# Attention in groups of sixteen key tiles, a score bank lent inside a group, and another order at the end of attention

**Profile.** One profiled execution on the slowest core, in us unless ns is written; L12 is line 12 of the kernel. 1 busy time (PEld: TensorE's weight loads), 2 busy tenths in 40 slices (PEclk: granted clock), 3 DMA queues, 4 the chain that ended last, 5 costly groups with the idle time before them and its releaser, 6 DMA issues. The chain is left out here.

```text
span 2699.7 us, 45334 instructions
## 1 busy us (share of the span) xinstructions
PE 2569.3 (95%) x12700; PEld 1493.7 (55%) x12700; DVE 1939.3 (72%) x3789; ACT 1884.6 (70%) x3323; POOL 406.6 (15%) x1356
## 2 busy tenths in 40 slices
PE   6999999999999999999999999999999999999978
PEld 3555465554755456554565545655466554665536
DVE  4887488865888568884788837888378883788725
ACT  3477866778567785777767777677866778667766
POOL 0022200221012210122001220012200222002220
PEclk9899999999999999999999999999999999999989
DMA  3000301003110031001210012100211002110001
GB/s 103 23 22 23 90 30 43 28 15 90 43 32 27 24 80 52 28 22 31 79 54 22 26 36 72 50 23 25 62 52 45 28 19 81 40 47 22 23 7 47
DMA packets 140956, 112.31 MB, mean 42 GB/s; under 512 B 9546, under 2 KB 135466, under 8 KB 140810
## 3 DMA queue, kind: packets, MB, share of 16 engines
q1 hardware_dynamic: 140810, 110.35, 14.2%
HBM read 51.60 MB, written 25.17 MB: 28 GB/s over the span
## 5 line engine op out<-in xcount | busy, mean ns | idle before, releaser
L451 ACT ACTIVATE PE_<-PS 128x512 f32<-128x512 f32 x2048 | 1042.4, 628 | 414.8 <-PE PS L964 410.7
L577 DVE TENSOR_REDUCE MP<-PS 128x1 f32<-128x512 f32 x1664 | 1014.4, 682 | 188.0 <-PE PS L880 188.0
L964 PE MATMUL PS<-QA,KA 128*128 128x512 f32 (+1 forms) x2048 | 814.7, 411 | 18.1 <-ACT PE_ L451 13.4
L880 PE MATMUL PS<-KA,QC 128*128 128x512 f32 x1664 | 682.2, 410 | 0.7 <-issue 0.7
L935 PE MATMUL PS<-PE_,V 128*32 128x512 f32 x4096 | 504.9, 601 | 8.6 <-ACT PE_ L451 8.6
L964 PEld LDWEIGHTS PS<-QA,KA 128*128 128x128 f32 x2048 | 381.1, 188 | 224.3 <-ACT PE_ L451 115.7
L880 PEld LDWEIGHTS PS<-KA,QC 128*128 128x128 f32 x1664 | 313.0, 188 | 234.8 <-issue 170.3
L1117 PE MATMUL PS<-XNT,W 96*128 96x512 f32 (+1 forms) x768 | 343.7, 598 | 2.8 <-issue 2.2
L332 POOL TENSOR_TENSOR TMP<-ST 128x4 f32<-128x4 f32 x192 | 35.9, 203 | 1719.8 <-DVE ST L612 1719.8
L572 DVE TENSOR_REDUCE MP<-PS 128x2 f32<-128x1024 f32 (+1 forms) x192 | 232.3, 1221 | 81.9 <-PE PS L874 81.4
L1153 PE MATMUL PS<-W,T 128*128 128x192 f32 x1536 | 271.6, 329 | 16.3 <-ACT T L502 12.2
(11 more groups left out here) (90 smaller groups left out, 1975.2 us busy)
## 6 DMA issues: line engine op xcount, KB each, us to landing
XL<-in_x SPq DMA_DIRECT2D x64, 384.0 KB, 3.5
XR<-in_x SPq DMA_DIRECT2D x64, 384.0 KB, 3.4
out_x<-X SPq DMA_DIRECT2D x64, 384.0 KB, 2.5
QC<-QA SPq DMA_DIRECT2D x208, 64.0 KB, 1.8
QA<-QA SPq DMA_DIRECT2D x64, 128.0 KB, 2.4
KA<-KA SPq DMA_DIRECT2D x64, 128.0 KB, 2.4
QC<-QA SPq DMA_DIRECT2D x8, 384.0 KB, 3.7
W<-in_fc SPq DMA_DIRECT2D x2, 288.0 KB
```

The costliest lines, as they stand in the source:

```text
L451: nc.scalar.activation(PE_[:, t % PS_SLOTS, :], PS[:, score_bank(j, t), :], ACT.Exp).then_inc(exp_done, 1)
L577: nc.vector.tensor_reduce(MP[:, tile, 2 * quarter + h:2 * quarter + h + 1], PS[:, bank + h, :], AX.X, ALU.max).then_inc(max_done, 1)
L880: nc.tensor.matmul(PS[:, bank + h, :], QC[:, slot * P:(slot + 1) * P], KA[:, (2 * quarter + h) * CH:(2 * quarter + h + 1) * CH], start=Tru ...
L964: nc.tensor.matmul(PS[:, score_bank(j, t), :], KA[:, t * P:(t + 1) * P], QA[:, bass.ds(j * CH, CH)], start=True, stop=True).then_inc(s2_do ...
```

**Timings so far.**

| what | value |
|---|---|
| time, median of 3 runs | 2700.51 us (2700.33 to 2703.09) |
| the profiled execution | 2701.48 us, span 2699.7 us |
| TensorE matmul (PE) busy | 2569.3 us, 95% |
| VectorE (DVE) busy | 1939.3 us, 72% |
| ScalarE (ACT) busy | 1884.6 us, 70% |
| GpSimd (POOL) busy | 406.6 us, 15% |
| granted TensorE clock, mean | 0.991 |

**Computes.**

```python
q = einsum('bhwc,cd->bhwd', x, w_q).reshape(b, 4096, 24)     # k, v alike
beta = softmax(einsum('bqd,bkd->bqk', q, k), axis=-1)
x = x + gamma * einsum('bhwd,dc->bhwc', einsum('bqk,bkd->bqd', beta, v), w_o)
xn = layernorm(x) * norm_w + norm_b
s = scan(xn, direction)                                       # rows, columns, or columns mirrored
h = gelu(depthwise_conv3(s @ fc1_w.T + fc1_b) + conv_b)
x = x + unscan(h @ fc2_w.T + fc2_b)
```

**Change tried.** Scores and sums of the full chunks go in groups of sixteen key tiles, and the buffer of exponentials holds sixteen tiles. Inside a group the tiles 0 to 10 use the score banks 4, 5 and 7, the tiles 11 to 15 only 4 and 5; bank 7 is lent to the output projection, which is issued behind the score of tile 12. The transposes, and the row of maxima, go to banks 0 and 1, between the scores and the sums of a chunk's second group, once the last maxima there are taken. The part of an image without halves (the second half of chunk 6, and chunk 7) runs in octets with five score banks, the scores issued ahead of the sums of the octet before; there VectorE normalises and copies the transposes, which ScalarE did. VectorE adds and normalises after sixteen halves instead of four or eight. The load of the residual is issued after the chunk's query loads. Removed code that the listing above shows is cut here.

```diff
--- before.py
+++ after.py
@@ -22,10 +22,14 @@
 NT = L // P
 G = 32
 OCT = 8
+GROUP = 2 * OCT
+LEND = 12
 RW = CH // WW
 NQ = NT // OCT
-PS_SLOTS = OCT
+PS_SLOTS = GROUP
 RING = (4, 5, 7)
+LATE = (4, 5)
+QUIET = (4, 5, 2, 3, 0)
 LN_EPS = 1e-5
 OW = C + 1
 OX = C + 2
@@ -192,9 +196,14 @@
         ]
         NW = len(loads)
 
-        def score_bank(j, t):
-            return (4, 5, 0, 1)[t % 4] if isinstance(j, int) and j == NCH - 1 else RING[t % OCT % 3]
+        def score_bank(t):
+            g = t % GROUP
+            return RING[g % 3] if g < LEND - 1 else LATE[(g - LEND + 1) % 2]
+        def quiet_bank(i):
+            return QUIET[i % len(QUIET)]
 
         def hidden_bank(m):
 
@@ -276,10 +285,7 @@
                 for k in range(tiles):
                     sp.wait_ge(s1_done, b * HALVES + j * (8 * QT) + 2 * (AHEAD + (k + 1) * QT))
                     load_query(j * 4 + (FIRST + 4 + k), (FIRST + k) % 4)
-                    if k == 1:
-                        residual(b, j)
-                if tiles < 2:
-                    residual(b, j)
+                residual(b, j)
 
             def attention(b):
                 with sp.Fori(0, NCH - 3) as j:
@@ -403,11 +409,11 @@
                 act.wait_ge(o_done, b * (2 * NCH) + j * 2 + 2)
                 nc.scalar.activation(PVS[:, :], PS[:, 6, :], ACT.Copy).then_inc(pvs_ready, 1)
 
-            def copy_xnt(b, c, k):
+            def copy_xnt(b, c, k, bank):
 
                 act.wait_ge(xnt_done, b * (2 * NCH) + c * 2 + (k + 3))
                 nc.scalar.activation(XNT[:, k, :].rearrange("p (w h) -> p w h", h=HH)[:, :, bass.ds(c * RW, RW)],
-                                     PS[0:HC, 7, :].rearrange("p (h w) -> p w h", w=WW), ACT.Copy).then_inc(xnt_a, 1)
+                                     PS[0:HC, bank, :].rearrange("p (h w) -> p w h", w=WW), ACT.Copy).then_inc(xnt_a, 1)
 
             def normalise(b, j, t):
 
@@ -435,49 +441,65 @@
                             for t in range(2 * (c - 2), 2 * (c - 1)):
                                 normalise(b, NCH - 1, t)
                         if c in (5, 6):
-                            copy_xnt(b, NCH - 1, c - 5)
+                            copy_xnt(b, NCH - 1, c - 5, 7)
 
             def maximum_row(j, source):
 
                 nc.scalar.activation(QA[0:1, bass.ds(j * CH, CH)], source, ACT.Copy).then_inc(qm_ready, 1)
 
+            def exponential(b, j, t, bank):
+                act.wait_ge(s2_done, b * (NCH * NT) + j * NT + (t + 1))
+                nc.scalar.activation(PE_[:, t % PS_SLOTS, :], PS[:, bank, :], ACT.Exp).then_inc(exp_done, 1)
+            def group(b, j, g, with_out):
+                act.wait_ge(pv_done, b * (NCH * NQ) + j * NQ + (2 * g + 2))
+                if with_out and g == 0:
+                    copy_sums(b, j - 1)
+                for t in range(g * GROUP, (g + 1) * GROUP):
+                    exponential(b, j, t, score_bank(t))
             def attend(b, j, with_out, with_turned):
-                last = isinstance(j, int) and j == NCH - 1
-                for t in range(NT):
+                group(b, j, 0, with_out)
+                if with_turned:
+                    for t in range(TC):
+                        normalise(b, j - 2, t)
+                group(b, j, 1, with_out)
+                if with_turned:
+                    act.wait_ge(xnt_done, b * (2 * NCH) + j * 2 - 1)
+                    maximum_row(j + 1, PS[HC:HC + 1, 0, :])
+                    copy_xnt(b, j - 2, 0, 0)
+                    copy_xnt(b, j - 2, 1, 1)
+                else:
+                    act.wait_ge(mrow_done, b * 3 + j + 2)
+                    maximum_row(j + 1, PS[0:1, 0, :])
+            def quiet(b):
+                for i in range(3 * GROUP):
+                    j, t = NCH - 2 + (GROUP + i) // NT, (GROUP + i) % NT
                     if t % OCT == 0:
 
-                        act.wait_ge(pv_done, b * (NCH * NQ) + j * NQ + (t // OCT + 2))
-                    act.wait_ge(s2_done, b * (NCH * NT) + j * NT + (t + 1))
...
-                        copy_xnt(b, j - 1, 0 if t == NT - 5 else 1)
+                        act.wait_ge(pv_done, b * (NCH * NQ) + j * NQ + (t // OCT + 1))
+                    if j == NCH - 1 and t == OCT:
+                        copy_sums(b, NCH - 2)
+                    exponential(b, j, t, quiet_bank(i))
+                    if i == OCT:
+                        act.wait_ge(xnt_done, b * (2 * NCH) + 2 * (NCH - 4) + 3)
+                        maximum_row(NCH - 1, PS[HC:HC + 1, 1, :])
 
             def attention(b):
                 act.wait_ge(mrow_done, b * 3 + 1)
                 maximum_row(0, PS[0:1, 7, :])
                 attend(b, 0, False, False)
                 attend(b, 1, True, False)
-                with act.Fori(2, NCH - 1) as j:
+                with act.Fori(2, NCH - 2) as j:
                     attend(b, j, True, True)
-                attend(b, NCH - 1, True, True)
+                group(b, NCH - 2, 0, True)
+                quiet(b)
 
             def hidden_chunk(b, c, s):
 
@@ -620,26 +642,56 @@
                         for h in range(2):
                             take_half(b, j * (4 * QT) + (AHEAD + u), h, (u // QT + FIRST) % 4, u % QT, 2 * (u % 2))
 
-                maxima(0, 4)
+                maxima(0, 2 * QT)
                 if with_out:
                     add_layer0(b, j - 1, 0)
                     token_statistics(b, j - 1, 0)
-                maxima(4, 8)
-                if units:
...
-                maxima(8, 4 * QT)
+                join_max(b, j + 1, j * (4 * QT) + (AHEAD + 2 * QT))
+                dve.wait_ge(nm_ready, b * NCH + j + 2)
+                if units > 2 * QT:
+                    maxima(2 * QT, 4 * QT)
+                    if with_out:
+                        add_layer0(b, j - 1, 1)
+                        token_statistics(b, j - 1, 1)
+            def normalise(b, j):
+                dve.wait_ge(rstd_ready, b * NCH + j + 2)
+                dve.wait_ge(xnt_done, b * (2 * NCH) + j * 2 + 2)
+                for t in range(TC):
+                    nc.vector.tensor_scalar(XN[:, t, :, 0:HC], X1[:, j * TC + t, :].rearrange("p (k c) -> p k c", k=2),
+                                            rstd[:, t:t + 1], nmr[:, t:t + 1], ALU.mult, ALU.add).then_inc(xn_ready, 1)
+            def copy_xnt(b, c, k, bank):
+                dve.wait_ge(xnt_done, b * (2 * NCH) + c * 2 + (k + 3))
+                nc.vector.tensor_copy(XNT[:, k, :].rearrange("p (w h) -> p w h", h=HH)[:, :, c * RW:(c + 1) * RW],
+                                      PS[0:HC, bank, :].rearrange("p (h w) -> p w h", w=WW)).then_inc(xnt_a, 1)
+            def quiet(b):
+                normalise(b, NCH - 4)
+                add_layer0(b, NCH - 3, 1)
+                token_statistics(b, NCH - 3, 1)
+                copy_xnt(b, NCH - 4, 0, 1)
+                copy_xnt(b, NCH - 4, 1, 7)
+                normalise(b, NCH - 3)
+                copy_xnt(b, NCH - 3, 0, 1)
+                copy_xnt(b, NCH - 3, 1, 7)
+                add_layer0(b, NCH - 2, 0)
+                add_layer0(b, NCH - 2, 1, 1)
+                token_statistics(b, NCH - 2, 0)
+                token_statistics(b, NCH - 2, 1)
+                normalise(b, NCH - 2)
+                copy_xnt(b, NCH - 2, 0, 1)
+                copy_xnt(b, NCH - 2, 1, 7)
 
             def attention(b):
                 attend(b, 0, 4 * QT, False)
                 with dve.Fori(1, NCH - 2) as j:
                     attend(b, j, 4 * QT, True)
                 attend(b, NCH - 2, 2 * QT, True)
-                attend(b, NCH - 1, 0, True)
+                quiet(b)
 
 
             step = [0]
@@ -886,14 +938,13 @@
                     place = ahead_bank(quarter, k) if bank is None else bank
                     scores_for_max(n, quarter * FIRST + k, k, quarter, place, 2 if free is None else free)
 
-            def output_projection(b, j, h, turned, bank=7):
+            def output_projection(b, j, h, bank=7, lent=None):
 
                 if h == 0:
                     pe.wait_ge(pvs_ready, b * NCH + j + 2)
-                    if turned is not None:
-                        pe.wait_ge(xnt_a, b * (2 * NCH) + turned)
+                if lent is not None:
+                    pe.wait_ge(xnt_a, b * (2 * NCH) + lent)
                 if h == 0 or bank == 7:
                     pe.wait_ge(x1_ready, b * (2 * NCH) + j * 2 + (h + 2))
                 for t in range(2):
@@ -901,15 +952,13 @@
                                            WO[:, :], start=True, stop=True)
                 ins.then_inc(o_done, 1)
 
-            def transpose_xn(b, j, k, rows=HC):
+            def transpose_xn(b, j, k, bank, rows=HC):
 
                 if k == 0:
-                    pe.wait_ge(x1_ready, b * (2 * NCH) + j * 2 + 4)
                     pe.wait_ge(xn_ready, b * NT + j * TC + (TC + 1))
-                else:
-                    pe.wait_ge(xnt_a, b * (2 * NCH) + j * 2 + 1)
                 for t in range(TC):
```

(199 more changed lines are left out.)

**Estimate beforehand.** TensorE was taken as the bound, VectorE close, with VectorE pacing a group's scores. Chunks save about 6 us and the end 7 per image: 8 x (6 + 7) = 104, hedged to 95, giving 2605 us, range 2550 to 2665.

**After the run.** Run time went down by 2.7%.

The changed kernel takes 2628.53 us (median of 4 runs, 2627.93 to 2628.79) against 2700.49 us: ratio 0.9731, 95% interval 0.9714 to 0.9748, 72 us or 9.0 us per image less. The profiled execution's span is 2627.0 us.

What follows compares the result with a forecast made beforehand.

Steps and rivals of the forecast that it cites:

- 13 us saved per image: Whole image: about 6 us from five full chunks and half of another, plus 7 us at the end without maxima.
- hedged to 95: Whole kernel: 8 x (6 + 7) = 104 us saved, lowered to 95 because GpSimd's statistics chain may delay the last transposes.
- With sixteen tiles, half of these hand-overs go: Full chunks: half the hand-overs of time between engines vanish, as sums start on exponentials long done; chunk 26.2 instead of 27.3.
- the forecast's saving in the chunks: Full chunks: 26.2 us instead of 27.3 each; five and half of another save about 6 us per image.
- The mis-sized term: the scores of a group, 8.4 us forecast: Group's scores: four banks hide only four maxima, so VectorE's pace gives 0.5 + 12 x 0.61 + 0.5 = 8.4 us, not 7.3.
- the projection hidden inside: Scores of a group: the output projection fits inside their 8.4 us at VectorE's pace.
- the forecast 14.0: A chunk's second group: 12.2 us as the first, plus 0.7 waiting for a maximum and 1.1 of transposes, both estimates.
- the 6 that were summed with half of the next: Full chunks: five at 26.2 us instead of 27.3 and half of another save about 6 us per image.
- The end: 7 us forecast: End without maxima: about 30 us instead of 36.9, with scores two octets ahead and VectorE normalising and copying.
- octets 6.4 us apart: End without maxima, before the change: octets needing only 4.03 us of exponentials come 6.4 us apart.
- The delay that the forecast feared: End of an image: the statistics chain on GpSimd may delay the last transposes; reason for hedging 104 to 95.
- The rival, a pair of scores at 0.61 us throughout and 2720 us in all: Chunks: maxima and exponentials alternately hold TensorE up, 9.8 us a group, chunk grows 1.7 us, end saves 7; slower 0.06.

**Why the prediction was right in direction and about a third too large in size.**

The forecast was 2605 us with a range of 2550 to 2665: 13 us saved per image, 104 in all, hedged to 95. The kernel took 2628.5 us, 72 less than before, and saved 9.05 us per image.

- **The main cause.** The 72 us have two halves. The first is the score bank lent to the output projection inside a group: TensorE no longer drains a whole set of scores before it can project. From the last score of a group to its sums it takes 0.43 us so, and 1.57 where the projection stands between them. With the bank kept in the ring and the projection put between scores and sums, the kernel took 2664.8 us, 36.3 more, and a chunk went from 26.66 back to 27.55 us; it was 27.53 before the change. The second is the end of attention, where TensorE issues an octet's scores before it sums the octet ahead, and VectorE takes the normalising and the copies from ScalarE. With each octet's sums put behind its own scores it took 2662.7 us, 34.2 more (up to 12.6 of them a copy that this experiment itself made late); with ScalarE given that work back it took 2680.0 us, 51.4 more (about 8 of them a fall of TensorE's clock). In the places that these experiments gave the work, the end needs both: from its first score to the last copy of the sums it takes 37.1 us with neither (the kernel before), 36.2 with VectorE's help alone (up to 1.6 of it the late copy), 37.2 with the scores ahead alone (in the images whose clock stayed at full), and 31.8 with both. With neither the lent bank nor the scores ahead, the kernel took 2700.3 us, the old time, with all else of the change in place (and that late copy, so the rest may hold up to 12.6 us).
- **"With sixteen tiles, half of these hand-overs go" was not the cause.** It was given as the reason for the saving in the chunks. Groups of sixteen without the lent bank have chunks of 27.55 us, octets before the change 27.53; with the lent bank, summing in octets gives 26.72 and in sixteens 26.66. The whole kernel with sums in octets took 2636.2 us, so the length of the group is worth 7.7 of the 72 us. The wait for exponentials that sets the hand-over was the projection's: it needed the bank that one of the last exponentials still read. So the forecast's saving in the chunks came near for a reason that was partly wrong.
- **The mis-sized term: the scores of a group, 8.4 us forecast and 9.09 measured.** The forecast let VectorE's maxima set the pace (twelve of 0.61 us) and hid the projection in the slack. By itself that pace came out about right: with the bank not lent, and the projection behind the scores, the last score starts 8.21 us after the group's first matmul. What failed is the projection hidden inside. With the bank lent, the last score starts after 8.66 us and the sums after 9.09, and VectorE's pace is not needed for this: with maxima over half the columns the scores took 9.10 us, the same. ScalarE's chain gives it by itself, because from tile 11 on the ring has only two banks. The score of tile 11 waits there for the tenth exponential and starts 5.86 us after the group's first matmul, with the short maxima as with the full ones. Then TensorE projects for 0.52 us, ScalarE runs out of scores for as long, and it begins the exponential of tile 13 only 2.15 us after tile 11's score. The last score waits for that one (0.65 us), and the sums follow 0.43 us later: 5.86 + 2.15 + 0.65 + 0.43 = 9.09. The sums were 0.2 us shorter than forecast (3.57 for 3.8), so the first group came to 12.66 instead of 12.2. The second came to the forecast 14.0 (496.33 to 510.33) by luck, as its errors cancel: 9.39 us to the transposes for 9.1, 1.04 for the transposes for 1.1, 3.57 for the sums for 3.8. A chunk takes 26.66 us, not 26.2, against 27.53, not 27.3. It saves 0.87 us, not 1.1, and five of them with their starts 4.0, not the 6 that were summed with half of the next. The forecast had no term for an image's first chunk, which has no projection and became 0.75 us slower (24.85 for 24.10), about 6 us over eight images.
- **The end: 7 us forecast, 5.0 to 5.4 measured**, by where it is taken to start. The forecast took TensorE's work and some waits for the bound, about 30 us; the end took 31.6. (It read octets 6.4 us apart before the change; they began 6.47 apart, at 589.85 and 596.32. No sum used it.) In the trace ScalarE's exponentials run in octets 4.5 to 5.5 us apart where their own work is 4.03: after each octet it still waits for scores that stand behind the sums. The delay that the forecast feared, GpSimd's statistics ahead of the last transposes, did not come: VectorE had scale and shift at 600.67 us, and the transposes began at 605.04, straight behind the sums ahead of them.
- **The rival, a pair of scores at 0.61 us throughout and 2720 us in all, did not happen.** The pairs kept 0.46 us for the first nine or ten tiles, since four score banks for VectorE and three for ScalarE absorb that many. Behind those, pairs did come 0.60 us apart until the wait for the late banks.
- **Busy time would have misled.** TensorE's matmul busy share rose from 95% to 97% while the time fell by 2.7%. The Trainium skill, "Trainium Kernel Development and Optimization", section "Performance Expectations", calls matmul busy time a bad metric of how close a kernel is to the roofline, because matmuls are pipelined. The trace agrees: the same 12700 matmuls are 2569.3 us busy before and 2538.7 after.

**What to carry to other kernels.**

When a small product has to share a buffer with a long stream, give it that buffer in the middle of the stream rather than after it: here the small product and the shorter ring among the last few tiles cost 0.45 us per group, and saved 1.14 between the last score and the sums. Before a longer batch is credited with a saving, look at which instruction waits at its edge and for which buffer; here the batch length was worth a tenth of the gain. Where two consumers have nearly the same pace, work out the chain of each: relieving one only moves the wait to the other.

**What the runs showed of the hardware.**

TensorE's clock fell within the attention stage behind waits, but not every time. With ScalarE given back the normalising at the end of attention (2680.0 us), TensorE was busy 2.09 us of a stretch of 3.80 that held a wait of 1.71 us; the granted clock was 0.77 there and 0.50 (1.2 GHz) in the 3.60 us after, in which sixteen matmuls took 3.64 us instead of 1.92. It was 0.79 in the next 3.60 us and 1.00 (2.4 GHz) in the 3.60 after those. The Trainium skill, "TensorE: Matmul & The Clock Gate", section "Part 1: The HAM clock gate", says that the clock is gated by how busy the engine has been and lists these two levels as its states. The stretch at 0.50 agrees, and those at 0.77 and 0.79 are means over both. The fall came in six of the eight images; in the other two the same wait of 1.71 us left the clock at 1.00, so the wait alone does not decide. It cost such an image 1.4 to 2.0 us (38.6 to 39.2 us for its end, and 37.2 without).

In the changed kernel the clock stayed at 1.00 through that part in all images. In the kernel before it fell there in one image of eight: it was 0.50 from 1578.0 to 1581.4 us, sixteen matmuls took 3.23 us instead of 1.92, and the image's end took 38.7 us instead of 37.1. So of the 72.7 us by which the two profiled spans differ, 1.6 are this one fall.
